# A softplus polynomial as ScalarE squares and GpSimd products, and a norm's affine step on ScalarE, in a Mamba and mixture-of-experts block

**Profile.** One profiled execution on the slowest core, in us unless ns is written; L12 is line 12 of the kernel. 1 busy time (PEld: TensorE's weight loads), 2 busy tenths in 40 slices (PEclk: granted clock), 3 DMA queues, 4 the chain that ended last, 5 costly groups with the idle time before them and its releaser, 6 DMA issues.

```text
span 323.0 us, 3727 instructions
## 1 busy us (share of the span) xinstructions
PE 255.6 (79%) x894; PEld 121.0 (37%) x894; DVE 223.8 (69%) x396; ACT 188.1 (58%) x404; POOL 148.4 (46%) x144
## 2 busy tenths in 40 slices
PE   7969528778688959989778888879899799999401
PEld 5712112222233312334323333346566456566300
DVE  1592989999999997799997998445474444447103
ACT  2777675656667845678346863286756556565300
POOL 7000368898777856478298981000027007100170
PEclk9969757989989985899858996999799999999955
DMA  7999100000000000000000024000001751202211
GB/s 242 348 300 344 32 0 2 1 0 0 0 0 2 0 1 0 1 0 0 2 16 20 23 76 119 0 3 0 2 9 49 213 172 50 82 3 65 91 49 49
DMA packets 25396, 19.11 MB, mean 59 GB/s; under 512 B 928, under 2 KB 23712, under 8 KB 25376
## 3 DMA queue, kind: packets, MB, share of 16 engines
q1 hardware_dynamic: 24208, 16.39, 17.0%
q0 software_dynamic: 1024, 2.10, 2.3%
q10 hardware_dynamic: 144, 0.38, 0.3%
HBM read 11.26 MB, written 7.60 MB: 58 GB/s over the span
## 4 chain that ended last, share of the span: by engine, by line
PE 39%; DVE 22%; issue 15%; POOL 12%; ACT 7%; DMA 4%; POOLq 0%; DVEq 0%
PE bank L769 29%; DVE h L610 9%; POOL u L287 5%; PE bank L944 4%; DVE hc L618 3%; POOL rows_in L303 3%; PE bank L936 2%; POOL hc L295 2%; POOL got L311 2%; DMA X<-x 1%; PE bank L918 1%; DVE y L562 1%; DVE y L580 1%; DMA rows<-rows_in 1%; PE bank L780 1%
## 5 line engine op out<-in xcount | busy, mean ns | idle before, releaser
L287 POOL TENSOR_TENSOR u<-dtx,Bs 128x512 f32<-128x512 f32 x64 | 85.1, 1340 | 30.9 <-DVE h L610 16.1
L769 PE MATMUL bank<-hc,ident 128*128 128x512 f32 x128 | 86.0, 761 | 4.9 <-POOL hc L295 4.4
L610 DVE TENSOR_TENSOR_SCAN h<-bank,u 128x512 f32<-128x512 f32 x64 | 77.1, 1213 | 2.1 <-ACT bank L430 2.1
L430 ACT ACTIVATE bank<-dt,cst,A 128x510 f32<-128x510 f32 x64 | 50.0, 781 | 23.5 <-DVE h L610 22.9
L769 PE MATMUL bank<-BC,sel 64*128 64x512 f32 x128 | 41.1, 570 | 26.3 <-DVE hc L618 21.6
L769 PE MATMUL bank<-Wgu,xt 128*128 x92 | 50.6, 632 | 3.6 <-DVE hid L735 1.5
L423 ACT ACTIVATE Bs<-bank 128x512 f32<-128x512 f32 x64 | 37.8, 590 | 21.2 <-PE bank L769 20.8
L728 DVE SCALAR_TENSOR_TENSOR th<-th,bank 128x256 f32<-128x256 f32 x46 | 19.4, 421 | 39.3 <-ACT th L496 39.2
L769 PEld LDWEIGHTS bank<-BC,sel 64*128 64x128 f32 x128 | 15.9, 206 | 75.9 <-DVE hc L618 45.3
L496 ACT ACTIVATE th<-bank,cst 128x256 f32<-128x256 f32 x46 | 21.9, 476 | 35.5 <-PE bank L769 35.3
L303 POOL DMA_INDIRECT rows_in<-tok,place x16 | 16.2, 1014 | 52.5 <-DVE place L653 49.2
(11 more groups left out here) (121 smaller groups left out, 300.9 us busy)
## 6 DMA issues: line engine op xcount, KB each, us to landing
rows_in<-blank SPq DMA_DIRECT2D x2, 1472.0 KB, 14.7
Wgu<-gate_w SPq DMA_DIRECT2D x1, 2048.0 KB, 10.1
Wgu<-up_w SPq DMA_DIRECT2D x1, 2048.0 KB, 15.6
rows_out<-rows SPq DMA_DIRECT2D x4, 512.0 KB, 5.0
rows<-rows_in SPq DMA_DIRECT2D x4, 384.0 KB, 5.2
rows<-rows_in SPq DMA_DIRECT2D x2, 448.0 KB, 6.7
X<-x SPq DMA_DIRECT2D x2, 256.0 KB, 4.5
rows<-rows_in SPq DMA_DIRECT2D x2, 256.0 KB, 2.9
```

Source lines behind the costliest of these rows:

```text
L287: g.tensor_tensor(u[:, k % 3], dtx[:, k // NS, :], Bs[:, k % 3], ALU.mult).then_inc(S["u_r"], 1)
L430: a.activation(inner[0], inner[1], ACT.Exp, scale=A[:, s:s + 1], bias=zero).then_inc(S["dA_r"], 1)
L610: v.tensor_tensor_scan(h[:, k % 3], bank[DECAY[k % 2]][:], u[:, k % 3], 0.0, ALU.mult, ALU.add)\
L769: return t.matmul(o, w, r, start=start, stop=stop).then_inc(S[name], 1)
```

**Old kernel.**

| what | value |
|---|---|
| times of three runs | 324.33, 327.9, 331.56 us |
| the profiled execution: its time, its span | 324.72 us, 323.0 us |
| mean granted TensorE clock, share of full speed | 0.868 |
| busy share: PE, DVE, ACT, POOL | 79%, 69%, 58%, 46% |
| scan steps on VectorE (start of first and last) | 43.0 and 198.1 us |

**Task.**

```python
dt = softplus(dt_raw @ dt_proj_w.T + dt_proj_b)
A = -exp(A_log)
def step(h, inp):                       # over the L = 256 tokens
    dt_t, B_t, C_t, x_t = inp
    dA = exp(dt_t[:, :, None] * A)
    h = dA * h + (dt_t * x_t)[:, :, None] * B_t[:, None, :]
    return h, einsum('bds,bs->bd', h, C_t)
...
y = layer_norm(ym + skip_scale * chunks) * norm_g + norm_b
x = x + (y @ proj_w.T + proj_b)
t = layer_norm(x)
out = x + sum over the two chosen experts of w_e * ((silu(t @ Wg_e) * (t @ Wu_e)) @ Wd_e)
```

**Change tried.** The polynomial of groups 1 to 3 is rewritten as a scaled square of (a square plus a constant), plus an affine function of w. ScalarE makes w, the two squares and the affine part in steps 0 to 11, one pass of 128x512 in each; GpSimd adds the two parts and multiplies by z, each in a step of its own; VectorE keeps the last operation (softplus_end), in steps 8, 12 and 16. GpSimd's product dtx of these groups moves from steps 8, 14 and 20 to 9, 13 and 17. The affine step of the chain's first norm (norm_g, norm_b) goes from VectorE to ScalarE, and parts 5 to 11 of the chain move one step later, except ScalarE's parts 3 and 4. Three constants are set at the start, and the sends of the first half move by up to one step.

```diff
+_a = LOG1P[3] / LOG1P[4] / 2
+_b = (LOG1P[2] / LOG1P[4] - _a * _a) / 2
+BETA, GAMMA = _a / 2, _b - _a * _a / 4
+R1, R0 = LOG1P[1] - 2 * _a * _b * LOG1P[4], LOG1P[0] - _b * _b * LOG1P[4]
+ROOT = float(np.sqrt(LOG1P[4]))
...
-CHAIN_PE = {1: 1, 2: 2, 4: 3, 6: 5, 7: 6, 9: 7, 11: 9, 13: 11}
-CHAIN_ACT = {3: 3, 5: 4, 8: 7, 10: 8, 12: 9}
-CHAIN_DVE = {0: 0, 1: 1, 2: 2, 5: 4, 6: 5, 7: 6, 10: 8, 11: 9, 12: 10, 13: 11}
+CHAIN_PE = {1: 1, 2: 2, 4: 3, 7: 5, 8: 6, 10: 7, 12: 9, 14: 11}
+CHAIN_ACT = {3: 3, 5: 4, 6: 5, 9: 7, 11: 8, 13: 9}
+CHAIN_DVE = {0: 0, 1: 1, 2: 2, 5: 4, 7: 5, 8: 6, 11: 8, 12: 9, 13: 10, 14: 11}
...
-SEND_STEPS = (49, 50, 52, 54, 55, 57, 58, 60)
+SEND_STEPS = (50, 51, 53, 54, 56, 57, 59, 60)
...
+            def softplus_product(gr, i):                      # GpSimd
+                if i == 0:
+                    pool.wait_ge(S["sq2_r"], gr)
+                    pool.wait_ge(S["aff_r"], gr)
+                    g.tensor_tensor(lr[:, gr, :], lr[:, gr, :], lw[:, gr, :], ALU.add).then_inc(S["ls_r"], 1)
+                else:
+                    pool.wait_ge(S["ls_r"], gr)
+                    g.tensor_tensor(lr[:, gr, :], lr[:, gr, :], dt[:, gr, :], ALU.mult).then_inc(S["lt_r"], 1)
...
-                if k % 6 == 2 and k // 6 in range(1, GROUPS):
-                    scan_source(k // 6)
+                if k % 4 in (2, 3) and k // 4 in range(1, GROUPS):
+                    softplus_product(k // 4, k % 4 - 2)
+                if k % 4 == 1 and k // 4 in range(2, GROUPS + 1):
+                    scan_source(k // 4 - 1)
...
+            def softplus_square(gr, i):                       # ScalarE
+                if i == 0:
+                    act.wait_ge(S["const2"], 3)
+                    act.wait_ge(S["lz_r"], gr + 1)
+                    a.activation(lw[:, gr, :], dt[:, gr, :], ACT.Square, bias=zero).then_inc(S["lw_r"], 1)
+                if i == 1:
+                    act.wait_ge(S["lw_r"], gr + 1)
+                    a.activation(lr[:, gr, :], lw[:, gr, :], ACT.Square, bias=beta).then_inc(S["sq1_r"], 1)
+                if i == 2:
+                    act.wait_ge(S["sq1_r"], gr)
+                    a.activation(lr[:, gr, :], lr[:, gr, :], ACT.Square, scale=ROOT, bias=root_gamma).then_inc(S["sq2_r"], 1)
+                if i == 3:
+                    act.wait_ge(S["sq1_r"], gr)
+                    a.activation(lw[:, gr, :], lw[:, gr, :], ACT.Identity, scale=R1, bias=r0).then_inc(S["aff_r"], 1)
...
+                if i == 5:                                    # chain, ScalarE
+                    act.wait_ge(S["norm_r"], HALVES + b + 1)
+                    a.activation(chk[:, hb, cs], xm[:, hb, cs], ACT.Identity, scale=p("norm_g"), bias=p("norm_b"))\
+                        .then_inc(S["y3_r"], 1)
...
                 scan_step(k)
+                if k // 4 + 1 < GROUPS:
+                    softplus_square(k // 4 + 1, k % 4)
...
-            for gr in range(1, GROUPS):                       # VectorE
-                square_z(gr)
+            def softplus_end(gr):
+                dve.wait_ge(S["lt_r"], gr)
+                v.scalar_tensor_tensor(dt[:, gr, :], bank[dt_bank(gr)][:], 0.0, lr[:, gr, :], ALU.max, ALU.add)\
+                    .then_inc(S["dt_r"], 1)
...
                     scale(hb, cs, HALVES + 2 * b)
-                    dve.wait_ge(S["norm_r"], HALVES + b + 1)
-                    v.tensor_scalar(chk[:, hb, cs], xm[:, hb, cs], p("norm_g"), p("norm_b"), ALU.mult, ALU.add)\
-                        .then_inc(S["y3_r"], 1)
...
-                if k // 6 + 1 < GROUPS:
-                    softplus(k // 6 + 1, k % 6)
+                if k % 4 == 0 and k // 4 in range(2, GROUPS + 1):
+                    softplus_end(k // 4 - 1)
```

More of the change, by code:

```diff
@@ L103, in build @@
         mean_w = sb("mean_w", [P, P])
-        cst = sb("cst", [P, 5])
+        cst = sb("cst", [P, 8])
         ident = sb("ident", [P, P])
@@ L163, in build @@
         lw = dtx
-        eps_in, eps, zero, mln2, rest_row = (cst[:, i:i + 1] for i in range(5))
+        eps_in, eps, zero, mln2, rest_row, beta, root_gamma, r0 = (cst[:, i:i + 1] for i in range(8))
         def p(name):
@@ L169, in p @@
             return par[:, a:b]
-        names = ("x_in0 x_in1 par_in wg_in wu_in wd_in const0 const1 ident_r one_r sel0 sel1 sel_r A_r cen_r sq_r mean_r "
+        names = ("x_in0 x_in1 par_in wg_in wu_in wd_in const0 const1 const2 ident_r one_r sel0 sel1 sel_r A_r cen_r sq_r mean_r "
                  "var_r ln_r rstd_r norm_r chk_r xi_r z_r tap0_r conv_r xc_r zs_r bc_r dtraw_r dtr_r dtp_r bch_r bcl_r "
-                 "abs_r lz_r lw_r lq_r lp_r dt_r dtx_r edge_r pB pC Bs_r dA_r u_r scan_r hc_r hp_r Cs_r red_r yg_r y_r op_r y2_r "
+                 "abs_r lz_r lw_r lq_r lp_r sq1_r sq2_r aff_r ls_r lt_r dt_r dtx_r edge_r pB pC Bs_r dA_r u_r scan_r hc_r hp_r Cs_r red_r yg_r y_r op_r y2_r "
                  "y3_r pj_r x1_r tn_r tok_p tok_r lg_r L_r top_r topi_r topf_r dif_r ex_r sum_r w0_r w1_r eq_r ch_r rank_r "
@@ L246, in _ @@
                 g.memset(cst[:, i:i + 1], value).then_inc(S["const0"], 1)
+            for i, value in enumerate((BETA, ROOT * GAMMA, R0)):
+                g.memset(cst[:, 5 + i:6 + i], value).then_inc(S["const2"], 1)
             g.memset(rest_row, 0.0).then_inc(S["rest0"], 1)
```

**Outcome.** The kernel now needs 2.6% more time.

The kernel after the change takes 330.13 us (median of four runs, 328.48 to 330.19) against 326.12 us (320.69 to 331.56): a ratio of 1.0265, with a 95% interval of 1.0212 to 1.0318, so it is slower. The profiled execution took 330.19 us, its span is 328.5 us, and its mean granted clock is 0.857. Against the profiled execution before (span 323.0 us) it shows 5.5 us of the loss.

What follows compares the result with a forecast made beforehand. The prediction took VectorE to bound the first group's scan, with GpSimd becoming the limit there after the change, and VectorE mostly to bound the chains inside the scan. Terms -1.5 - 2.5 + 1 = -3 us gave 324.9 us, range 318.5 to 331.5.

Steps and rivals of the forecast that it cites:

- the price of a GpSimd product: First group's scan: 1.42 us each was expected to fall to 1.27 us once VectorE's contending operations are gone.
- the work taken off VectorE: First group's scan: the polynomial's operations leave VectorE, 13 us taken off it, for a much smaller gain near 1.5 us.
- the term of +1 us: Last chain: its second part starts one tile slot (about 1.8 us) later, less TensorE's present 2 us wait; counted +1 us.
- the 2 us for which TensorE stood waiting for the affine step: Last chain: TensorE's present wait, taken as due to the affine step and subtracted from the later slot's cost.
- the term of -1.5 us: First group's scan, about 42 to 90 us: 48 us fall to about 46.5, with GpSimd becoming the limit.
- 2 us for hand-offs: First group's scan: some 2 us for hand-offs between three engines, on top of GpSimd's 44.5 us for 35 products.
- The rival that the prediction named: First group: GpSimd stays at 1.42 us, hand-offs stall, 4 us growth, lower clock, about 335 us; slower by over 2%: 0.14.
- The third term: Three chains inside the scan: VectorE loses the affine step's 2.9 us in mostly VectorE-bound stretches; gain 2 to 2.5 us.
- 0.6 us: ScalarE's twelve added passes: about 0.6 us each, judged by its copies, with room on ScalarE.

**Why the prediction was wrong.**

The forecast was 324.9 us, 1% faster, as the sum of three terms: 1.5 us gained in the first group, 2 to 2.5 us (2.5 in the sum) gained in the chains inside the scan, 1 us lost at the last chain. The kernel is slower by 2.65% (2.1 to 3.2%). All three terms were wrong in one direction, though the price of a GpSimd product and the work taken off VectorE were right.

**The main cause is the last chain's later slot**, the term of +1 us. With the chain of the last batch entry alone put back to its old tables and its affine step to VectorE, the ratio to before fell from 1.0265 (1.0212 to 1.0318) to 1.0092 (1.0018 to 1.0165); with the affine step and its tables alone, the polynomial untouched, it was 1.0237. In the profiled executions, which show 3.1 us of their 5.5 us here, the second half's rows are sent one tile later, so TensorE waits 2.29 us for them where it was 0.48, and behind that idle time the next two tiles run at the lower of its two clock levels (1.2 instead of 2.4 GHz): gate and up products of 2.07 and 1.91 us instead of 1.02 to 1.12. From the first tile of the first half to the fifth of the second it takes 63.27 us instead of 60.17: the term is 3.1 us, not 1, of which the wait makes 1.8 and the slow start 1.4. The other profiles agree: 65.1 and 65.2 us in two more kernels with the later slot, 59.7 to 62.1 in three more with the old one. The 62.1, with the polynomial moved alone, shows that the slot is not the only way to such a wait: there the rows landed 1.8 us later after the last send than before, TensorE waited 2.29 us, and its clock fell again. Two things were mis-sized. The clock behind the wait was left out. And the 2 us for which TensorE stood waiting for the affine step were counted as a saving, as though the affine step were what it waited for. ScalarE's order in the last chain of the kernel after the change shows what it was:

```profile
216.72 1.28 ACT L498 ACT_TABLE_LOAD   x1
218.02 0.47 ACT L370 ACTIVATE sq<-bank,cst 128x256 f32<-128x256 f32 x1
218.53 0.51 ACT L372 ACTIVATE sq<-sq,cst 128x256 f32<-128x256 f32 x1
219.05 1.28 ACT L510 ACT_TABLE_LOAD   x1
220.35 0.47 ACT L538 ACTIVATE th<-bank,cst 128x256 f32<-128x256 f32 x1
220.72 0.38 ACT L545 ACTIVATE hidt<-bank 128x256 f32<-128x256 f32 x1
```

The two operations on sq are the norm's Ln and Exp. TensorE waits behind these 4 us of table loads, Ln and Exp either way: 2.0 us for the affine step before, 2.2 us for the copy of a tile's hidden values (L545) after. The Trainium skill, in "ScalarE: Activation LUTs", section "What ACT_TABLE_LOAD costs", gives 1283 ns for the load, and the trace agrees with 1.28 us; the further 1380 ns of drain that it gives do not show here, as the next operation starts within 0.02 us.

**The second cause is GpSimd in the first group**, the term of -1.5 us. The prediction took the longer price of a GpSimd product (1.42 us) to fall to 1.27 us, and it did. The Trainium skill, "SBUF — State Buffer", section "Who interferes with whom", says that a VectorE instruction with two SBUF inputs contends with a GpSimd instruction that reads SBUF, and that one with at most one such input, outside the modes that use two ports, does not. The trace agrees: the polynomial's products on VectorE averaged 910 and 1133 ns beside GpSimd, and with them gone GpSimd's products took 1.27 us. The step that failed was to add up GpSimd's work (44.5 us) with 2 us for hand-offs and call that the length. In the 48 us from 42 to 90 us GpSimd was idle for 8.7 us, as it had been for 8.6 us before, 4.2 of them now for three hand-offs of 1.4 us from VectorE; and its products stand in one fixed order, so that a state ready at 63.71 us was weighed only at 70.02, behind dtx, three inputs and two products. The scan and TensorE both wait for that weighing, and TensorE's clock falls there too (granted 0.72 instead of 0.89 at 60 to 76 us). From scan 0 to scan 20 it took 52.17 us against 48.31. With the six products left out it took 48.07 us, with ScalarE's twelve passes left out 52.51, and with the weighing of this group given to VectorE 48.76. The rival that the prediction named, GpSimd staying at 1.42 us with every hand-off stalling the scan and the clock falling, came true only in its stalls and its clock: the loss came at the short price.

These 3.9 us have two halves. The sixteen steps of the first group took 39.4 us against 37.5, but 35.6 with the six products left out and 36.0 with the weighing given to VectorE: there GpSimd's added work is the cause, and without it the forecast gain of 1.5 us is there. The four steps behind them took 12.8 us against 10.8, and still 12.4 and 12.8 with those two edits. In the kernel after the change the state of step 17, ready at 86.20 us, is weighed only at 90.07, TensorE waits for it, and VectorE for TensorE:

```profile
85.16 1.27 POOL L290 TENSOR_TENSOR dtx<-dt,xc 128x512 f32<-128x512 f32 x1 [1.40 <-DVE dt L646]
86.39 3.73 POOL L296 TENSOR_TENSOR u<-dtx,Bs 128x512 f32<-128x512 f32 x3
90.07 1.71 POOL L304 TENSOR_TENSOR hc<-h,Cs 128x512 f32<-128x512 f32 x1
91.84 2.07 PE L811 MATMUL bank<-hc,ident 128*128 128x512 f32 x2 [2.94 <-POOL hc L304]
95.04 0.48 DVE L712 SCALAR_TENSOR_TENSOR chk<-chk,par,bank 128x256 f32<-128x256 f32 x1 [2.67 <-PE bank L811]
```

The dtx of the last group, which the change moved from step 20 to step 17, now stands ahead of that weighing and itself waits 1.40 us for VectorE; before the change it came behind it (the weighing at 86.24 us, the dtx at 87.47). That this move costs the 2 us is argued from the order, not tested by a run.

What the first group loses is in part made up later, in the profiles at least: 4.1 us behind at scan 20, 2.1 at tile 0. Why is not settled; the polynomial alone made up ground too (105.37 us from scan 20 to scan 63 against 106.74), so the chain's relief cannot be the whole of it.

**The third term, 2 to 2.5 us gained in the chains inside the scan, did not come.** With the chain alone changed, VectorE's busy time from 92 to 199 us fell by 3.1 us (97.73 to 94.67), just as counted; but its waits there rose from 8.4 to 11.8 us, and scan 20 to scan 63 took 0.9 us longer. The work left VectorE, and the chain's links, one step later each, were waited for instead. That VectorE had been busy for 91% of that time did not make it the limit there.

How the 2.65% divide between these causes is open. The polynomial's move alone, with the old last chain, measured 1.019 (1.0107 to 1.0272), so the losses do not simply add. Nor is a gain shown once both causes are removed: with the last chain put back and VectorE weighing the first group the ratio was 1.0101 (0.9872 to 1.033).

**What to carry to other kernels.**

Before work is moved to an engine with time to spare, look at what it does for others and in which order: an engine that works in program order delays everything behind the new work, and the wait shows on its consumers, here the scan and TensorE. A stage's length is not the sum of its busiest engine's work; the waits that this engine already has stay, and hand-offs add to them. Where a chain ends in a transfer that TensorE needs next, one slot later can cost the wait and the slow start behind it, so ask first what TensorE will stand idle for.

**What the runs showed of the hardware.**

A ScalarE square of 128x512 from SBUF took 709 to 720 ns in the mean of each of the three lines that make one, where the copies of the same size out of PSUM took 589 to 593; the prediction had counted 0.6 us. The affine step of 128x256 took 587 to 620 ns on ScalarE against 411 to 1247 ns on VectorE before. A VectorE product of two SBUF operands, the gating of a finished group's y by z (128x512), took between 0.69 and 4.06 us in the kernel after the change. The longest one, in its timeline, sat through three GpSimd products that followed one another without a gap, and ended only behind the third:

```profile
170.25 1.28 POOL L296 TENSOR_TENSOR u<-dtx,Bs 128x512 f32<-128x512 f32 x1
170.46 4.05 DVE L670 TENSOR_TENSOR y<-y,zs 128x512 f32<-128x512 f32 x1
171.47 1.27 POOL L304 TENSOR_TENSOR hc<-h,Cs 128x512 f32<-128x512 f32 x1
172.69 1.27 POOL L296 TENSOR_TENSOR u<-dtx,Bs 128x512 f32<-128x512 f32 x1
```
